# Attention projection as three f16 products of split operands, and an earlier way for the reciprocals

**Trace summary.** How to read it: one execution, slowest core, us unless ns; L and a number is a source line. 1 busy time by engine, 2 the same in 40 slices (tenths; PEclk the granted TensorE clock), 3 DMA queues, 4 the chain that set the end, 5 groups by cost and what they waited for, 6 DMA issues and landing times. The chain is left out here.

```text
span 1400.6 us, 27384 instructions
## 1 busy us (share of the span) xinstructions
PE 1308.9 (93%) x9946; PEld 644.4 (46%) x9946; DVE 937.5 (67%) x1813; ACT 736.3 (53%) x956; POOL 415.0 (30%) x688
## 2 busy tenths in 40 slices
PE   4897789999999999999999999999999998999999
PEld 2333344544545454454545445454545444444554
DVE  6974767767675776767686775867677675844262
ACT  2164365656466565646546564655655563654421
POOL 1331324233232323324232332323233332323110
PEclk9999899999999999999999999999999999999999
DMA  6213021220303122030302213040211203020200
GB/s 181 88 33 114 28 92 42 78 79 24 125 17 108 42 79 78 24 127 17 128 21 88 69 40 110 17 140 17 96 53 73 64 23 117 17 79 16 75 18 15
DMA packets 70358, 92.89 MB, mean 66 GB/s; under 512 B 11244, under 2 KB 41548, under 8 KB 70220
## 3 DMA queue, kind: packets, MB, share of 16 engines
q1 hardware_dynamic: 70220, 91.09, 19.8%
HBM read 36.97 MB, written 25.69 MB: 45 GB/s over the span
## 5 line engine op out<-in xcount | busy, mean ns | idle before, releaser
L588 ACT ACTIVATE probs<-psB,exp_scale 128x1024 f32<-128x1024 f32 x320 | 356.2, 1113 | 274.7 <-PE psB L1152 273.4
L1245 PE MATMUL psC<-h1h,w 128*128 128x512 f16 x992 | 379.6, 383 | 1.6 <-issue 1.6
L1245 PE MATMUL psC<-h1l,w 128*128 128x512 f16 x992 | 377.3, 380 | 0.0
L512 POOL TENSOR_SCALAR_AFFINE_SELECT probs<-probs 128x256 f32<-128x256 f32 (+1 forms) x448 | 196.7, 452 | 405.9 <-ACT probs L588 405.8
L520 POOL TENSOR_SCALAR_AFFINE_SELECT diag<-diag 128x1024 f32<-128x1024 f32 x104 | 113.6, 1093 | 326.9 <-ACT diag L596 326.9
L596 ACT ACTIVATE diag<-psA 128x1024 f32<-128x1024 f32 x104 | 106.6, 1025 | 100.4 <-PE psA L1075 99.7
L1174 PE MATMUL psV<-probs,vv 128*32 128x512 f32 (+3 forms) x2048 | 152.8, 439 | 6.8 <-POOL probs L512 5.5
L1245 PEld LDWEIGHTS psC<-h1h,w 128*128 128x128 f16 x992 | 96.9, 98 | 132.8 <-issue 48.5
L906 DVE SCALAR_TENSOR_TENSOR h1l<-psC,h1h 128x512 f16<-128x512 f32 x124 | 84.1, 688 | 87.9 <-ACT h1h L621 87.1
L1245 PEld LDWEIGHTS psC<-h1l,w 128*128 128x128 f16 x992 | 97.5, 98 | 87.6 <-issue 1.6
L906 DVE SCALAR_TENSOR_TENSOR h2l<-psC,h2h 128x512 f16<-128x512 f32 x124 | 84.9, 684 | 73.0 <-ACT h2h L621 73.0
(11 more groups left out here) (211 smaller groups left out, 1884.3 us busy)
## 6 DMA issues: line engine op xcount, KB each, us to landing
outs<-osum SPq DMA_DIRECT2D x64, 256.0 KB, 2.1
x_in<-in_L_attn_x SPq DMA_DIRECT2D x16, 512.0 KB, 6.3
qS<-qkh SPq DMA_DIRECT2D x32, 256.0 KB
kS<-qkh SPq DMA_DIRECT2D x32, 256.0 KB, 2.9
att<-outs SPq DMA_DIRECT2D x32, 256.0 KB
rsum<-recips SPq DMA_DIRECT2D x32, 256.0 KB
x<-in_L_attn_x SPq DMA_DIRECT2D x16, 512.0 KB, 7.3
out<-x SPq DMA_DIRECT2D x32, 256.0 KB, 2.2
```

The source lines that it names most:

```text
L512: last = pool.affine_select(out=d, in_=d, compare_op=ALU.is_ge, fill=0.0, base=0, pattern=[[0, d.shape[1]], [1, P]], channel_multiplier=-1)
L588: act.activation(probs[:, slot(par, u), :, :], psB[:, :, :], ACT.Exp, scale=exp_scale[:, 0:1]).then_inc(s_exp, 1)
L1245: done = pe.matmul(c_bank(c, m), w1[:, k, m * P:(m + 1) * P], h1[part][:, k, :], start=(k == 0 and part == 0), stop=(k == KF - 1 and part ...
```

**Old kernel.**

| what | value |
| --- | --- |
| time, median of 3 runs | 1402.06 us (1401.98 to 1403.14) |
| the profiled execution: its time, its span | 1402.33 us, 1400.6 us |
| TensorE (PE) busy, share of the span | 1308.9 us, 93% |
| VectorE (DVE) busy | 937.5 us, 67% |
| ScalarE (ACT) busy | 736.3 us, 53% |
| GpSimd (POOL) busy | 415.0 us, 30% |
| granted TensorE clock, mean | 0.99 of full speed |
| f32 matmuls of the projection, L1190 | 128 instructions, 256 records, 66.9 us busy |
| ACT, 128x512 from PSUM to f16, L621 | 0.595 us each |
| DVE, 128x512 f32 times f32, L897 (the division) | 32 of them, median 0.692 us |

**Task.**

```python
def layer(x):                                   # x: (16, 512, 256) f32
    h = layernorm(x)                            # no gain, no bias
    q, k, v = (split_heads(h @ W + b) for W, b in ((Wq, bq), (Wk, bk), (Wv, bv)))
    att = einsum('bhtd,bhsd->bhts', q, k) / sqrt(16)
    att = softmax(where(causal, att, -inf))     # causal, 512 x 512 for each of 16 heads
    o = einsum('bhts,bhsd->bhtd', att, v)       # back to (16, 512, 256)
    y = o @ Wo + bo                             # the projection
    x = x + layernorm(y) * gamma + beta
    z = layernorm(x)
    h = relu(s0 * concat([z, -z]) @ sign(k0)) * 2   # 512 -> 1024
    h = relu(s1 * h @ sign(k1)) * 2                 # 1024 -> 1024
    return x + s2 * h @ sign(k2)                    # 1024 -> 256
```

**Change tried.** The scaled Wo and the divided attention are each split into a high and a low f16 part, and the projection becomes three f16 products (high by high, attention low by Wo high, attention high by Wo low) in place of one f32 product. ScalarE rounds the attention to its high part and VectorE takes the difference, for each half of each row; the same is done for Wo once, in iteration 1, with a scale found from its largest entry, and the bias step takes the scale out again. The largest entry needs a reduction, one matmul that spreads it and another reduction, in iteration -1. The scale of v is found with its bias in it, which adds a load of `bv` and two small VectorE operations to the setup. On SyncE the reciprocals leave ahead of the loads of `att`, and the load of x for the residual now comes before that of x for the row to come; both still stand behind `recips_back`.

```diff
--- before.py
+++ after.py
...
@@ -62,7 +63,10 @@
         wqk = [sb(f"wqk{n}", [P, 4, KC, P], f16) for n in "hl"]
         wv = [sb(f"wv{n}", [P, KC, C], f16) for n in "hl"]
         wo = sb("wo", [P, KC, C], f32)
+        wo_ = [sb(f"wo{n}", [P, KC, C], f16) for n in "hl"]
+        ws = sb("ws", [P, 8], f32)
         bqk = sb("bqk", [P, 4], f32)
+        bvk = sb("bvk", [P, KC], f32)
         rows = sb("rows", [P, 4, C], f32)
         bv_r, bo_r, gamma_r, beta_r = (rows[:, n, :] for n in range(4))
         w0 = sb("w0", [P, KC, F], f16)
@@ -97,6 +101,7 @@
         probs = sb("probs", [P, RING, 2, T], f32)
         osum = [sb(f"osum{n}", [P, T], f32) for n in range(2)]
         att = sb("att", [P, KC, T], f32)
+        att_ = [sb(f"att{n}", [P, KC, T], f16) for n in "hl"]
         rsum = sb("rsum", [P, KC, T], f32)
         rs_c = sb("rs_c", [P, T // 8], f32)
 
@@ -363,6 +376,7 @@
                     for e in range(2):
                         src = b[e * P:(e + 1) * P].rearrange("(h c d o) -> c d h o", c=KC, d=D, o=1)[j % 2]
                         sp.dma_start(bqk[e * ROWS:(e + 1) * ROWS, j:j + 1], src).then_inc(s_bias, 16)
+                sp.dma_start(bvk[:, :], bv.rearrange("(k p o) -> p k o", p=P, o=1)).then_inc(s_bias, 16)
             sp.dma_start(rows[:, 0, :], bv.partition_broadcast(P)).then_inc(s_wts, 16)
             sp.dma_start(wo[:, :, :], Wo.rearrange("(k p) n -> p k n", p=P)).then_inc(s_wts, 16)
             for n, s in enumerate((s0, s1, s2)):
@@ -436,16 +450,16 @@
                 if not looped and i == -1:
                     units()
                 for step in range(STEPS):
-                    if c is not None and step == 3:
+                    if c is not None and step == 1:
+                        recips_out(c, par)
+                    if c is not None and step == 2:
                         outputs_back(c, par)
-                    if c is not None and step == 5:
-                        recips_out(c, par)
-                    if c is not None and step == 8:
+                    if c is not None and step == 4:
                         recips_back(c, par)
-                    if xn is not None and step == 8:
+                    if xn is not None and step == 22:
                         sp.wait_ge(s_xT, 2 * xn)
                         sp.dma_start(x_in[:, :, :], xv[xn]).then_inc(s_x, 16)
-                    if c is not None and step == 9:
+                    if c is not None and step == 17:
                         if past(c, 1):
                             sp.wait_ge(s_out, 32 * (c - 1))
                         sp.dma_start(x1[par][:, :, :], xv[c]).then_inc(s_res, 16)
@@ -611,6 +625,15 @@
                     act.wait_ge(s_units, 32)
                 act.activation(mT[:, :], psV[0:3 * H, :].bitcast(f16)[:, 0:T], ACT.Copy).then_inc(s_mT, 1)
 
+            def attention_high(c, n):
+                act.wait_ge(s_att, 2 * c + n + 1)
+                cols = slice(n * (T // 2), (n + 1) * (T // 2))
+                act.activation(att_[0][:, :, cols], att[:, :, cols], ACT.Copy).then_inc(s_ath, 1)
+
+            def wo_high():
+                act.wait_ge(s_wos, 4)
+                act.activation(wo_[0][:, :, :], wo[:, :, :], ACT.Copy, scale=ws[:, 4:5]).then_inc(s_woh, 1)
+
             def z_high(c, k):
                 act.wait_ge(s_z, 2 * c + k + 1)
                 act.activation(zT[0][:, k, :], z_bank(c, k), ACT.Copy).then_inc(s_zh, 1)
@@ -639,6 +662,11 @@
                         for g in range(NG):
                             if step == PV_AT[g] + 1:
                                 pv_copy(b, g)
+                    if not looped and i == 1 and step == 31:
+                        wo_high()
+                    for n in range(2):
+                        if c is not None and own_step(i, step) == DIVIDE_AT[n] + 1:
+                            attention_high(c, n)
                     for k in range(KC):
                         if c is not None and step == z_steps(i)[k] + 1:
                             z_high(c, k)
@@ -730,7 +758,8 @@
                     dve.wait_ge(s_sus, steps[0])
 
                 bound, f, rf = su[:, 0:6], su[:, 6:12], su[:, 12:18]
-                dve.wait_ge(s_bias, 16 * 8)
+                dve.wait_ge(s_bias, 16 * 9)
+                dve.scalar_tensor_tensor(out=su[:, 32:34], in0=bvk[:, :], scalar=-1.0, in1=bvk[:, :], op0=ALU.mult, op1=ALU.max)
                 step(dve.scalar_tensor_tensor(out=su[:, 18:22], in0=bqk[:, :], scalar=-1.0, in1=bqk[:, :],
                                               op0=ALU.mult, op1=ALU.max))
                 dve.wait_ge(s_su, 1)
@@ -738,6 +767,8 @@
                                   apply_absolute_value=True)
                 step(dve.tensor_reduce(su[:, 4:6], psB[:, 0, :].rearrange("p (b c) -> p b c", c=C), AX.X, ALU.max,
                                        apply_absolute_value=True))
+                dve.scalar_tensor_tensor(out=su[:, 4:6], in0=su[:, 4:6], scalar=float(C), in1=su[:, 32:34],
+                                         op0=ALU.mult, op1=ALU.add)
                 step(dve.scalar_tensor_tensor(out=su[:, 0:4], in0=su[:, 22:26], scalar=float(C), in1=su[:, 18:22],
                                               op0=ALU.mult, op1=ALU.add))
                 step(dve.tensor_scalar(f, bound, 1.0e-15, None, ALU.max))
@@ -753,8 +784,8 @@
                 dve.tensor_scalar(exp_scale[:, :], su[:, 29:30], D ** -0.5 * TOP ** -2, None, ALU.mult)
                 dve.tensor_scalar(scale_w[:, 0:2], rf[:, 0:2], TOP / XN_SCALE, None, ALU.mult)
                 dve.tensor_scalar(scale_w[:, 2:4], f[:, 0:2], su[:, 30:31], TOP / XN_SCALE, ALU.mult, ALU.mult)
-                dve.tensor_scalar(scale_w[:, 4:6], rf[:, 4:6], 1.0, None, ALU.mult)
-                step(dve.tensor_scalar(scale_w[:, 6:8], rf[:, 4:6], XN_SCALE, None, ALU.mult))
+                dve.tensor_scalar(scale_w[:, 4:6], rf[:, 4:6], TOP, None, ALU.mult)
+                step(dve.tensor_scalar(scale_w[:, 6:8], rf[:, 4:6], XN_SCALE * TOP, None, ALU.mult))
                 dve.tensor_tensor(diags, ident[:, None, :].to_broadcast([P, 8, P]),
                                   scale_w[:, :, None].to_broadcast([P, 8, P]), ALU.mult).then_inc(s_dg, 1)
                 step(dve.tensor_scalar(scale_b[:, :], scale_w[:, 0:4], XN_SCALE, None, ALU.mult))
@@ -779,6 +810,38 @@
                 dve.wait_ge(s_wsc, 2)
                 dve.tensor_tensor(wv[1][:, :, :], wv_raw, wv[0][:, :, :], ALU.subtract).then_inc(s_wrdy, 1)
 
+            def wo_row_max():
+                dve.tensor_reduce(ws[:, 0:1], wo[:, :, :].rearrange("p k c -> p (k c)"), AX.X, ALU.max,
+                                  apply_absolute_value=True).then_inc(s_wom, 1)
+                dve.wait_ge(s_wom, 1)
+                dve.tensor_scalar(diag_t, ident[:, :], ws[:, 0:1], None, ALU.mult).then_inc(s_wod, 1)
+
+            def wo_max():
+                dve.wait_ge(s_wob, 1)
+                dve.tensor_reduce(ws[:, 1:2], psV[:, 0:P], AX.X, ALU.max).then_inc(s_wom, 1)
+
+            def wo_parts():
+
+
+                steps = [0]
+
+                def step(ins):
+
+                    steps[0] += 1
+                    ins.then_inc(s_wos, 1)
+                    dve.wait_ge(s_wos, steps[0])
+
+                dve.wait_ge(s_wom, 2)
+                step(dve.tensor_scalar(ws[:, 2:3], ws[:, 1:2], 1.0e-15, None, ALU.max))
+                bits = ws[:, 2:3].bitcast(i32)
+                step(dve.tensor_scalar(bits, bits, 0x7F800000, None, ALU.bitwise_and))
+                step(dve.reciprocal(ws[:, 3:4], ws[:, 2:3]))
+                dve.tensor_scalar(ws[:, 5:6], ws[:, 2:3], 1.0 / (TOP * WO_TOP), None, ALU.mult)
+                step(dve.tensor_scalar(ws[:, 4:5], ws[:, 3:4], WO_TOP, None, ALU.mult))
+                dve.wait_ge(s_woh, 1)
+                dve.scalar_tensor_tensor(out=wo_[1][:, :, :], in0=wo[:, :, :], scalar=ws[:, 4:5], in1=wo_[0][:, :, :],
+                                         op0=ALU.mult, op1=ALU.subtract).then_inc(s_wol, 1)
+
             def signs():
 
                 dve.wait_ge(s_scl, 16 * 3)
@@ -896,6 +959,11 @@
                 cols = slice(n * (T // 2), (n + 1) * (T // 2))
                 dve.tensor_tensor(att[:, :, cols], att[:, :, cols], rsum[:, :, cols], ALU.mult).then_inc(s_att, 1)
 
+            def attention_low(c, n):
+                dve.wait_ge(s_ath, 2 * c + n + 1)
+                cols = slice(n * (T // 2), (n + 1) * (T // 2))
+                dve.tensor_tensor(att_[1][:, :, cols], att[:, :, cols], att_[0][:, :, cols], ALU.subtract).then_inc(s_atl, 1)
+
             def z_low(c, k):
                 dve.wait_ge(s_zh, 2 * c + k + 1)
                 dve.tensor_tensor(zT[1][:, k, :], z_bank(c, k), zT[0][:, k, :], ALU.subtract).then_inc(s_zl, 1)
@@ -916,8 +984,9 @@
                 dve.wait_ge(s_wo, 2 * c + n + 1)
                 if not past(c):
                     dve.wait_ge(s_rows, 16 * 3)
```

(44 more changed lines are left out.)

**Effect.** New time over old: 0.9916, so faster.

The changed kernel takes 1391.04 us (median of 7 runs, 1387.89 to 1396.83) against 1402.19 us (7 runs) for the kernel before: the ratio is 0.9916, 95% interval 0.9897 to 0.9935, so about 11 us or 0.8% faster. The forecast was 1379 us with a range from 1366 to 1392: the time lies 1 us inside its edge, and the gain is half of what was forecast.

A forecast was written before the change was run, and what follows sets the result against it. The prediction took TensorE, busy for 93% of the span, to bound the kernel. Its terms summed as 1402 - 21.4 - 5 + 3 = 1378.6, say 1379 us, range 1366 to 1392.

The forecast's parts named there:

- product term: TensorE's projection: twelve f16 matmuls in place of four f32 ones per half save 21.4 us over 32 halves.
- Step 1: TensorE's projection: a half takes 1.32 us in place of 1.99 us, saving 0.67 us, 21.4 us over 32 halves.
- Step 2: Division to projection: earlier spread, some 2 us per row, nearly cancels the split operands' longer way; 5 us of gain.
- step 3: Added ScalarE and VectorE work delays hand-overs to TensorE, 2 us lost; setup and split of Wo cost 1 us more.
- way to a slower kernel: At the projection, split attention late every row: TensorE waits 48 us more in all, giving 1429 us; chance of slower 0.04.

**Why the forecast had the direction right and twice the gain.**

**The main cause: two effects of opposite sign, of which the small-looking reordering is the larger.** Sending the reciprocals ahead of the returning outputs, with the loads of x swapped behind, made the kernel 23.1 us faster by itself (1378.55 against 1401.68 us), and 20.6 us without the swap. The split projection made it 20.6 us slower by itself (1422.28 us). On top of the new order it costs 12.5 us (1391.04 - 1378.55), which leaves the measured 11 us. So the kernel became faster in spite of the split and not by it.

Why the gain is half of the forecast is another question with another answer. The forecast had three terms: 21.4 us for the cheaper product, 5 us net for the new order against the longer way of the split operands, and 3 us lost elsewhere. The last two together were to bring 2 us and brought nothing that shows (1402.00 us with all the splitting, the new order and the f32 product, 1401.68 us for the kernel before); the first brought 11.0 us. That product term holds 10.4 of the 12 us that are missing.

That the time still fell into the range, which ends at 1392 us, is partly luck: it is 1 us inside, and the interval of the measured ratio reaches past it (0.9935 x 1402.19 = 1393.1 us).

**Step 1, missed: the cheaper product was to save 21.4 us; it saved 11.0.** This is the step that failed. The forecast took the modelled length of an f32 half, 1.99 us, but in that row the next product starts 1.83 us after it, and in rows without a wait 1.72 us. Start to start it is 1.83 against 1.32 us or 1.72 against 1.31 us, 0.51 or 0.41 us and not 0.67 us a half; over all 32 halves, with the splitting kept, it is 60.2 us against 44.6 us, so 15.6 us less. Of these, 6.6 us came back as waiting, which the forecast had put at nothing: TensorE, which works through its list in order and got to the late operands earlier, waited 24.0 us for the split attention where it waited 19.8 us with the f32 product, and in 12 rows the second half stood 0.2 us more for VectorE's bias step. That leaves 9.0 us, as between the two spans (1402.3 and 1393.3 us); between the medians it is 11.0 us (1402.00 against 1391.04 us).

**Step 2, right that the earlier spread and the longer way to the operands nearly cancel; 5 us of gain beside it did not show.** The forecast was some 2 us per row for each, and 5 us of gain. The traces have it: 2.2 us less from the reciprocals' leaving to their spread (4.30 to 2.09 us), 1.8 us more from the division to the projection (0.75 to 2.54 us, where nothing but the division is waited for). In time the order gave 23.1 us and the splitting with the f32 product kept cost 23.5 us (1402.00 against 1378.55 us), and directly 1402.00 us stand against 1401.68 us. The 23.5 us hold the 3 us of step 3 too, so the two steps together were forecast at 2 us of gain and measured at 0.3 us of loss, with an interval from 2.7 us of gain to 4.1 us of loss: the times do not tell the two apart. The wait at the projection does. The forecast's 5 us were to come from long waits that shrink most, but the rows with short waits lost what slack they had: a row whose reciprocals were there in time still stood for 0.50 us, and with the f32 product kept TensorE's wait at the projection went from 17.7 us in 11 rows to 19.8 us in 16, and not down.

**Step 3, right in size as far as it can be told: 3 us for added work, setup and the split of Wo.** It is held in the 23.5 us: TensorE's wait for ScalarE's exponentials is 5.5 us with the splitting and 2.4 us with the new order alone. Most of these 3.1 us stand in one place. At the split of Wo ScalarE stood for 1.3 us until its scale came, TensorE for 2 us, and then ran at a granted clock of 0.50; the delay against the kernel before grew by 3.3 us there. With that split pulled apart the stall and the dip were gone and the wait for the exponentials was 3.0 us, yet the time was 1390.16 us against 1391.04 us, which the runs don't tell apart.

**How the waits turn into time.** With the order alone the wait fell by 13.6 us (17.7 to 4.1) and the span by 22.5 us. Another 6.6 us is busy time. Nearly all of the difference lies at the projection: from the start of the last product ahead of a half to that of the first product behind it, summed over the 32 halves, it is 90.7 us in the kernel before, 69.0 us with the new order alone, 90.1 us with the splitting and the f32 product, and 81.0 us in the changed kernel. In the kernel before, waits of 1.9 to 3.1 us at the projections near 375, 1180 and 1260 us were followed by matmuls of twice the spacing and a granted clock of 0.50; at these projections both are absent with the order alone, where only the first row's projection has a granted clock of 0.50. The Trainium skill says in "TensorE: Matmul & The Clock Gate", under "What's actually happening", that the clock has two levels, 1.2 and 2.4 GHz, and drops after idleness. The traces agree that it falls behind idle time, and show that not each long wait brings it: with the split alone the granted clock was 0.50 for 6 us behind a wait of 3.12 us and stayed at 1.00 behind one of 3.20 us. That kernel was busy 13.0 us longer than the changed one with the same products (1306.8 and 1293.8 us), and its time was 12 us above what had been expected from its waits.

The reason for the 2.2 us is what the reciprocals queue behind. In the kernel before, their 32 KB went behind two loads of 256 KB of outputs, landed 4.5 us after their issue (median), and the spread, which needs them in DRAM, was issued 4.3 us later; ahead of the loads they landed after 1.9 us, and the spread came 2.1 us later. The forecast counted only this. Counted from the first issue of the group it is more, 693.61 - 687.92 = 5.69 us before and 2.09 us after, since the reciprocals no longer stand behind the issue of the outputs' loads either. The Trainium skill says in "DMA: Bandwidth & Descriptors", under "Queues, rings and completion order", that each DMA engine takes the descriptors of a ring in their order; the traces agree, as in the 16 rows before the lag was 4.3 to 5.0 us, and with the order alone 1.8 to 2.2 us in 15 rows and 3.4 us in one. In the changed kernel it was 1.8 to 2.1 us in 11 rows and 2.9 to 4.0 us in five; the runs don't show why.

**What stays open.** The forecast's way to a slower kernel, the split attention late in every row, is what the split alone did: its wait at the projection was 49.7 us in 16 rows, and it took 1422.28 us. With the new order it was averted in part (24.0 us). A longer distance for both halves of the projection was not tried. With the first half alone two steps later the wait for the split operands fell to 1.4 us, but the second half then waited 21.0 us for the bias step and the kernel took 1418.82 us.

**What to carry to other kernels.**

When a change has two parts that meet at one hand-over, run each part alone: the sum of 11 us hid a gain of 23 us and a loss of 12 us. Splitting an operand saves on the engine that multiplies but adds two engines and two hand-overs to the operand's way; before the saving is counted, compare the slack of that hand-over, row by row, with the added way (here a zero wait in a third of the rows was no slack worth 1.8 us). Take what a matmul costs from the distance of starts, in a place where nothing was waited for, and put a small transfer that starts a chain ahead of the large ones that only have to be there at its end.

**What the runs showed of the hardware.**

- A half of the projection as four f32 matmuls of 128x256 takes 1.83 us from its start to the next product's where it had to wait for its operand, and 1.72 us where it had not; as twelve f16 ones it takes 1.32 and 1.31 us. So the f32 form costs 1.3 to 1.4 times three f16 products, less than the lengths of its records say (1.99 and 1.89 us).
- A wait costs more than its length. Besides the clock, the two halves of the f32 projection start 4.87 us apart in a row in which the first had to wait (701.56 and 706.43) and 4.53 us apart with the order alone, where it had not. Of these 0.34 us, 0.1 us is the f32 half itself (1.83 and 1.72 us), and the rest is that the second half starts 0.45 us and not 0.21 us behind the product before it, right after VectorE, late itself, has ended the bias step of the first half. These are the rows of the latter:

```profile
691.05 1.89 PE L1190 MATMUL psV<-wo,att 128*128 128x256 f32 x8
692.77 0.38 PE L1245 MATMUL psC<-h1h,w 128*128 128x512 f16 x1
...
695.58 1.89 PE L1190 MATMUL psV<-wo,att 128*128 128x256 f32 x8
```

- The loads of x, issued earlier against the row's other transfers, take longer to land (median of the next x 6.3 us before and 9.4 us after, of the residual's x 7.3 and 9.0 us), and nothing is lost by it: GpSimd's wait for the residual's x fell from 64.0 us in 16 rows to 23.3 us in 2.
